# Two gates of an LSTM step with their weights stationary instead of their state

### What is the reference?

```python
def step(carry, xw_t):                       # LSTM; xw_t = x_t @ Wx + b
    prev_h, prev_c = carry
    a = xw_t + prev_h @ Wh
    i, f, o = (sigmoid(a[:, n * H:(n + 1) * H]) for n in range(3))
    g = tanh(a[:, 3 * H:])
    next_c = f * prev_c + i * g
    next_h = o * tanh(next_c)
...
def step(carry, wx_t):                       # spiking layer
    ut = a * (ut - st) + (1.0 - a) * (wx_t + st @ Vz)
    st = (ut - 1.0 > 0)
```

### Which lines change?

The products of f and i stay as they were, f first, each in its own bank. For g and o the operands swap roles: the weights are stationary, in pieces of 32 columns (g) and 64 columns (o), and the two columns of h move through them; the sums come out with the units on the partitions, and ScalarE takes its tanh straight from PSUM. The scan of three elements per value is arranged anew, and one tanh on ScalarE is placed ahead of its loop.

```diff
+G_COLS, O_COLS = 32, 64
...
-        def product(ps, rows, left, w, start, lo=0, hi=HB):
+        def product(ps, rows, left, w, start, gate=0):
             for k in range(HALVES):
                 for j in range(GROUPS):
-                    last = nc.tensor.matmul(ps[C * j:C * j + rows, 0:hi - lo], left(k), w[:, k, j, lo:hi],
+                    lo = gate + HB * j
+                    last = nc.tensor.matmul(ps[C * j:C * j + rows, 0:HB], left(k), w[:, k, lo:lo + HB],
...
+        def product_unit(ps, right, w, gate, width, cols):
+            for m in range(HALVES):
+                for k in range(HALVES):
+                    for at in range(0, 128, width):
+                        lo = gate + 128 * m + at
+                        last = nc.tensor.matmul(ps[at:at + width, m, cols], w[:, k, lo:lo + width], right(k),
+                                                start=False, stop=k == HALVES - 1, skip_group_check=True)
+            return last
...
-                product(ig_ps, TALL, lambda k: h_left(s, k, TALL, at), wh_sb, False, *I)
-                product(ig_ps, TALL, lambda k: h_left(s, k, TALL, ROWS + at), wh_sb, False,
-                        *G).then_inc(ig_summed, 1)
-                product(f_ps, ROWS, lambda k: h_left(s, k, ROWS, at), wh_sb, False, *F).then_inc(f_summed, 1)
-                product(o_ps, ROWS, lambda k: h_left(s, k, ROWS, at), wh_sb, False, *O).then_inc(o_summed, 1)
+                product(f_ps, ROWS, lambda k: h_left(s, k, at), wh_sb, False, F).then_inc(f_summed, 1)
+                product(i_ps, ROWS, lambda k: h_left(s, k, at), wh_sb, False, I).then_inc(i_summed, 1)
+                for ps, gate, width, summed in ((g_ps, G, G_COLS, g_summed), (o_ps, O, O_COLS, o_summed)):
+                    product_unit(ps, lambda k: h_of(s)[:, k, :], wh_sb, gate, width,
+                                 slice(at, at + BATCH)).then_inc(summed, 1)
...
-            for ps, unit, summed, ready in ((ig_ps, igt_ps, ig_summed, igt_ready),
-                                            (f_ps, ft_ps, f_summed, ft_ready)):
+            for ps, unit, summed, ready in ((f_ps, ft_ps, f_summed, ft_ready),
+                                            (i_ps, it_ps, i_summed, it_ready)):
                 dve.wait_ge(summed, t + 1)
                 nc.vector.transpose(unit, ps[:, 0:HB]).then_inc(ready, 1)
-            dve.wait_ge(ig_ready, t + 1)
-            nc.vector.scalar_tensor_tensor(out=by_half(scan_add[:, :, 2]), in0=gates_ig[:, :, 0, :],
-                                           scalar=1.0, in1=gates_ig[:, :, 1, :], op0=ALU.add,
-                                           op1=ALU.mult).then_inc(scan_ready, 1)
-            dve.wait_ge(scan_ready, 3 * (t + 1))
+
+            dve.wait_ge(forget_parts, 2 * (t + 1))
+            nc.vector.scalar_tensor_tensor(out=scan_add[:, :, 2], in0=tf[:, :], scalar=1.0, in1=c_half[:, :],
+                                           op0=ALU.add, op1=ALU.mult).then_inc(scan_parts, 1)
+
+            dve.wait_ge(scan_parts, 3 * (t + 1))
...
             dve.wait_ge(o_ready, t + 1)
-            nc.vector.transpose(ot[:, :], o_rows).then_inc(h_parts, 1)
...
-            nc.vector.tensor_scalar(scan_add[:, :, 0:2], scan[:, :, 2:3].to_broadcast([128, KB, 2]),
-                                    0.5, None, ALU.mult).then_inc(scan_ready, 1)
+            nc.vector.tensor_scalar(c_half[:, :], scan[:, :, 2], 0.5, None, ALU.mult).then_inc(forget_parts, 1)
...
-                act.wait_ge(igt_ready, t + 1)
-                nc.scalar.activation(
-                    gates_ig[:, :, :, :].rearrange("p k g b -> p (k g) b"),
-                    igt_ps.rearrange("p (m r) -> p m r", r=ROWS)[:, :, BATCH * s:BATCH * (s + 1)],
-                    ACT.Tanh, scale=0.5).then_inc(ig_ready, 1)
                 act.wait_ge(ft_ready, t + 1)
-                nc.scalar.activation(by_half(scan_mul[:, :, 1]), batch_rows(ft_ps),
-                                     ACT.Tanh, scale=0.5).then_inc(scan_ready, 1)
+                nc.scalar.activation(by_half(tf[:, :]), batch_rows(ft_ps),
+                                     ACT.Tanh, scale=0.5).then_inc(forget_parts, 1)
+                act.wait_ge(it_ready, t + 1)
+                nc.scalar.activation(by_half(scan_add[:, :, 1]), batch_rows(it_ps),
+                                     ACT.Tanh, scale=0.5).then_inc(scan_parts, 1)
+                act.wait_ge(g_summed, t + 1)
+                nc.scalar.activation(by_half(scan_mul[:, :, 2]), g_ps[:, :, BATCH * s:BATCH * (s + 1)],
+                                     ACT.Tanh).then_inc(scan_parts, 1)
                 act.wait_ge(o_summed, t + 1)
-                nc.scalar.activation(o_rows, o_ps[:, 0:HB], ACT.Tanh, scale=0.5).then_inc(o_ready, 1)
+                nc.scalar.activation(by_half(to[:, :]), o_ps[:, :, BATCH * s:BATCH * (s + 1)], ACT.Tanh,
+                                     scale=0.5).then_inc(o_ready, 1)
...
+            act.wait_ge(cond_in, 16 * 2)
+            nc.scalar.activation(tf[:, :], cond_sb[:, :], ACT.Tanh).then_inc(table_ready, 1)
+            act.wait_ge(table_ready, 1)
             with chunk_loop(mybir.EngineType.Activation, 0) as t0:
                 act_chunk(act, t0)
```

More of the change, by code:

```diff
@@ L17 @@
 GATES = 4
-ORDER = [0, 3, 1, 2]
-ZW = GATES * HB
-I, G, F, O = ((g * HB, (g + 1) * HB) for g in range(GATES))
+F, I, G, O = (g * HID for g in range(GATES))
+ORDER = [1, 0, 3, 2]
+ZW = GATES * HID
 STEPS = 8
@@ L34 @@
 PARTS = 3
-TALL = 2 * ROWS
-PAD = TALL - BATCH
+PAD = ROWS - BATCH
 WIDE = PAD + BATCH + PAD
@@ L55, in sem @@
             return ctx.enter_context(nc.semaphore(name))
[L58 to L69, removed]
+        wx_sb = sb("wx_sb", [128, HALVES, ZW])
+        wh_sb = sb("wh_sb", [128, HALVES, ZW])
+        wt_sb = sb("wt_sb", [128, HALVES, HID])
+        v_sb = sb("v_sb", [128, HALVES, HID])
+        eye_sb = sb("eye_sb", [128, HALVES, HID])
+        noteye_sb = sb("noteye_sb", [128, HALVES, HID])
+        bias_sb = sb("bias_sb", [PARTS * C, ZW])
+        bias_rest = sb("bias_rest", [PARTS * C, ZW])
+        bias_part = sb("bias_part", [PARTS * C, 2, ZW], BF16)
+        bias_bf = sb("bias_bf", [PARTS * C, ZW], BF16)
+        ones_first = sb("ones_first", [1, ROWS])
         idle_bf = sb("idle_bf", [128, WARM_COLS], BF16)
-        ones_bf = sb("ones_bf", [PARTS * C, 3 * ROWS], BF16)
-        a_row = sb("a_row", [128, GROUPS, HB])
-        oma_row = sb("oma_row", [128, GROUPS, HB])
+        ones_bf = sb("ones_bf", [PARTS * C, ROWS], BF16)
+        a_row = sb("a_row", [128, HID])
+        oma_row = sb("oma_row", [128, HID])
         a_raw = sb("a_raw", [128, HALVES])
@@ L76, in build @@
         cond_sb = sb("cond_sb", [128, KB])
-        x_seed = sb("x_seed", [128, HALVES, 3 * ROWS])
+        x_seed = sb("x_seed", [128, HALVES, ROWS])
         x_res = sb("x_res", [128, HALVES, ROWS])
@@ L81, in build @@
         h_pad = sb("h_pad", [128, STEPS + 1, HALVES, WIDE])
-        gates_ig = sb("gates_ig", [128, HALVES, 2, BATCH])
-        ot = sb("ot", [128, HB])
+        tf = sb("tf", [128, KB])
+        c_half = sb("c_half", [128, KB])
+        to = sb("to", [128, KB])
+        scan_mul = sb("scan_mul", [128, KB, 3])
         scan_add = sb("scan_add", [128, KB, 3])
@@ L94, in build, with h_left @@
         out_unit = sb("out_unit", [128, HALVES, ROWS])
-        ig_ps, f_ps, o_ps = bank("ig_ps"), bank("f_ps"), bank("o_ps")
+        f_ps, i_ps, o_bank, g_bank = bank("f_ps"), bank("i_ps"), bank("o_ps"), bank("g_ps")
         unit_ps, ft_bank = bank("unit_ps"), bank("ft_ps")
-        igt_ps, o_rows = unit_ps[:, 0:HB], unit_ps[:, HB:2 * HB]
+        it_ps = unit_ps[:, 0:HB]
         ft_ps, c_tanh = ft_bank[:, 0:HB], ft_bank[:, 2 * HB:2 * HB + KB]
         scan = ft_bank[:, HB:HB + 3 * KB].rearrange("p (m s) -> p m s", s=3)
[L102 to L107, removed]
+        g_ps, o_ps = (b[:, 0:HALVES * ROWS].rearrange("p (k r) -> p k r", r=ROWS) for b in (g_bank, o_bank))
+        wy_ps, rec_ps = bank("wy_ps"), bank("rec_ps")
+        def h_left(slot, k, at):
+            return h_pad[:, slot, k, PAD - at:PAD - at + ROWS]
         def h_of(slot):
@@ L124, in build @@
         idle_ready = sem("idle_ready")
-        bias_scaled = sem("bias_scaled")
+        ones_ready = sem("ones_ready")
         bias_in = sem("bias_in")
@@ L128, in build @@
         bias_ready = sem("bias_ready")
+        table_ready = sem("table_ready")
         setup = sem("setup")
@@ L132, in build @@
         xr_in = sem("xr_in")
-        x_cleared = sem("x_cleared")
         seeded = sem("seeded")
-        ig_summed = sem("ig_summed")
         f_summed = sem("f_summed")
+        i_summed = sem("i_summed")
+        g_summed = sem("g_summed")
         o_summed = sem("o_summed")
-        igt_ready = sem("igt_ready")
         ft_ready = sem("ft_ready")
+        it_ready = sem("it_ready")
         o_ready = sem("o_ready")
-        ig_ready = sem("ig_ready")
-        scan_ready = sem("scan_ready")
+        forget_parts = sem("forget_parts")
```

(129 more changed lines are left out.)

### Where does the old version spend its time?

How to read it: one execution, slowest core, us unless ns; L and a number is a source line. 1 busy time by engine, 2 the same in 40 slices (tenths; PEclk the granted TensorE clock), 3 DMA queues, 4 the chain that set the end, 5 groups by cost and what they waited for, 6 DMA issues and landing times.

```text
span 2181.7 us, 219461 instructions
## 1 busy us (share of the span) xinstructions
PE 1511.7 (69%) x94280; PEld 1335.3 (61%) x94280; DVE 1802.5 (83%) x10526; ACT 781.0 (36%) x4224; POOL 560.2 (26%) x2577
## 2 busy tenths in 40 slices
PE   6766676667666666766676667666766676676665
PEld 5666666666666666666666666666666666666664
DVE  6888888888888888888888888888888888888886
ACT  2333333333333333333333333333333333333332
POOL 2222222222222222222222222222222222222222
PEclk7999999999999999999999999999999999999998
DMA  2000000000000000000000000000000000000000
GB/s 72 3 4 3 3 3 3 3 3 3 3 3 3 3 3 3 3 4 3 3 3 4 3 3 3 3 3 3 3 3 3 3 3 3 3 3 3 3 3 3
DMA packets 73104, 10.22 MB, mean 5 GB/s; under 512 B 72096, under 2 KB 72224, under 8 KB 72832
## 3 DMA queue, kind: packets, MB, share of 16 engines
q1 hardware_dynamic: 72544, 9.46, 2.7%
q10 hardware_dynamic: 544, 0.53, 0.1%
HBM read 7.87 MB, written 2.10 MB: 5 GB/s over the span
## 4 chain that ended last, share of the span: by engine, by line
DVE 38%; PE 30%; ACT 22%; issue 9%; ACTq 1%; DMA 0%; SPq 0%; POOLq 0%; POOL 0%; DVEq 0%
PE ig_ps L163 29%; DVE unit_ps L237 11%; DVE ft_ps L237 10%; DVE ft_ps L243 9%; ACT L314 7%; ACT ft_ps L324 7%; DVE h_pad L255 7%; ACT ft_ps L319 7%; ACT gates_ig L314 1%; DVE scan_add L239 1%; ACTq L463 1%; DMA wh_sb<-wh 0%; PE rec_ps L163 0%; PE f_ps L163 0%; DVE wh_sb L499 0%
## 5 line engine op out<-in xcount | busy, mean ns | idle before, releaser
L163 PE MATMUL ig_ps<-wh_sb,h_pad 128*32 128x64 f32 x32768 | 670.3, 222 | 653.5 <-DVE h_pad L255 651.8
L163 PEld LDWEIGHTS ig_ps<-wh_sb,h_pad 128*32 128x32 f32 x32768 | 510.9, 110 | 821.4 <-DVE h_pad L255 819.5
L314 ACT ACTIVATE gates_ig<-unit_ps 128x8 f32<-128x8 f32 x1024 | 182.1, 178 | 1153.6 <-DVE unit_ps L237 1152.2
L328 POOL TENSOR_TENSOR decay<-u,a_unit 128x4 f32<-128x4 f32 x1024 | 206.2, 201 | 1312.3 <-DVE u L226 1297.2
L163 PE MATMUL rec_ps<-v_sb,spikes 128*2 128x64 f32 x16416 | 419.9, 220 | 6.7 <-DVE spikes L229 6.7
L163 PE MATMUL o_ps<-wh_sb,h_pad 128*16 128x64 f32 x16384 | 419.0, 220 | 1.6 <-issue 1.6
L163 PE MATMUL f_ps<-wh_sb,h_pad 128*16 128x64 f32 x16384 | 418.9, 220 | 1.4 <-issue 1.4
L237 DVE STREAM_TRANSPOSE unit_ps<-ig_ps 128x64 f32<-128x64 f32 x1024 | 271.4, 265 | 152.4 <-PE ig_ps L163 42.3
L163 PEld LDWEIGHTS o_ps<-wh_sb,h_pad 128*16 128x16 f32 x16384 | 293.4, 97 | 2.7 <-issue 2.7
L163 PEld LDWEIGHTS f_ps<-wh_sb,h_pad 128*16 128x16 f32 x16384 | 293.3, 97 | 0.8 <-issue 0.8
L163 PEld LDWEIGHTS rec_ps<-v_sb,spikes 128*2 128x2 f32 x16416 | 280.9, 85 | 9.0 <-DVE spikes L229 9.0
(11 more groups left out here) (72 smaller groups left out, 1303.6 us busy)
## 6 DMA issues: line engine op xcount, KB each, us to landing
x_seed<-x SPq DMA_DIRECT2D x128, 16.0 KB, 2.1
x_res<-x SPq DMA_DIRECT2D x128, 16.0 KB, 1.7
out<-out_unit SPq DMA_DIRECT2D x128, 16.0 KB, 1.4
wx_sb<-wx SPq DMA_DIRECT2D x1, 1024.0 KB, 6.9
wh_sb<-wh SPq DMA_DIRECT2D x1, 1024.0 KB, 9.0
bias_sb<-bias ACTq DMA_DIRECT2D x1, 384.0 KB, 3.2
wt_sb<-wt SPq DMA_DIRECT2D x1, 256.0 KB, 8.9
v_sb<-v SPq DMA_DIRECT2D x1, 256.0 KB, 9.1
```

The lines of the kernel that those rows point to most:

```text
L163: last = nc.tensor.matmul(ps[C * j:C * j + rows, 0:hi - lo], left(k), w[:, k, j, lo:hi], start=start and k == 0, stop=k == HALVES - 1, ski ...
L314: nc.scalar.activation(gates_ig[:, :, :, :].rearrange("p k g b -> p (k g) b"), igt_ps.rearrange("p (m r) -> p m r", r=ROWS)[:, :, BATCH * ...
L328: nc.gpsimd.tensor_tensor(decay[:, :], u[:, :], a_unit[:, :], ALU.mult).then_inc(decay_ready, 1)
```

### What were the times without the change?

| what | before |
|---|---|
| time, median of three runs | 2183.45 us |
| the profiled execution: its own time | 2183.55 us |
| its span in the trace | 2181.7 us |
| TensorE busy (matmuls) | 1511.7 us, 69% |
| TensorE busy (weight loads) | 1335.3 us, 61% |
| VectorE busy | 1802.5 us, 83% |
| ScalarE busy | 781.0 us, 36% |
| GpSimd busy | 560.2 us, 26% |
| chain that ended last, by engine | VectorE 38%, TensorE 30%, ScalarE 22%, issue 9% |
| granted TensorE clock, mean | 0.99 |

### Did it help?

Slower: a run takes 56.6% more time than it did.

| what | before | after |
|---|---|---|
| time, median | 2183.43 us | 3419.91 us (3417.45 to 3420.13) |
| ratio, 95% interval | | 1.566 (1.5633 to 1.5687) |
| span of the profiled execution | 2181.7 us | 3415.6 us |
| granted TensorE clock, mean | 0.99 | 0.502 |
| TensorE busy (matmuls) | 69% | 98% |

A forecast was written before the change was run, and what follows sets the result against it. It took one chain per time step, h to h, 1024 times, as the bound, not any engine's total. From 2183 it took 113 us (shorter steps) and 26 us (table load), giving 2044; predicted 2045 us, between 1970 and 2115.

The forecast's parts named there:

- f's 0.41 us: TensorE, each step: f's products alone ahead of the first transposition take 0.41 us, against 0.70 for i and g together.
- the sentence on the other side: Strongest way to slower: g's and o's loads don't overlap, or the granted clock falls; about 2400 us, slower given 0.16.
- a drop: TensorE's granted clock falls with so little data moved; time about 2400 us, within the 0.16 for slower.
- a late sum of o: Loads don't overlap, o's sum comes some 0.4 us late every step, holding ScalarE's queue; about 2400 us, within 0.16.
- o just ahead of the tanh of c: TensorE to ScalarE, each step: if weight loads overlap across column groups, o's sum is done just before c's tanh.
- the prediction had 1.95: Chain of one time step, h to h: 1.95 us, 0.11 less than before, or 113 us in all.
- The seeding of the sums: Once per chunk: seeding may take back part of the 26 us gained from the table load.
- the table load: ScalarE, once per eight-step chunk: 1.28 us load moved outside the loop, gaining 0.2 us for each of 128 chunks, 26 us.
- f's transposition starts 0.75 us after h (0.77 was forecast): VectorE, each step: behind the spikes, f's transposition can start about 0.77 us after h rather than 0.94.
- from the end of i's transposition to h: End of each step's chain: 0.63 us as before, plus about 0.05 for g's tanh, between i's tanh and the scan.

### Why was the prediction wrong?

**The main cause is TensorE's clock.** The changed kernel ran at 1.2 GHz from about 11 us on (mean granted clock 0.502, against 0.99 before), because with both gates turned half of a step's products move two columns instead of 64, and this stream doesn't hold the upper level (with o turned back and g alone moving two columns, the clock was 0.986). With nothing changed but 64 columns moved through the same weights, zeros but for two, the clock was 0.995 and the time fell from 3419.91 to 2556.58 us. With the kernel's own two columns, lifted to full clock by products of zeros once per chunk, the clock fell back to half within about 10 us, with TensorE idle for 0.51 us at most at a time, less than the 0.64 us that the kernel before waits in every step at full clock. At half clock an ordinary step takes 2.99 us, at full clock, in the steps behind those products of zeros, 2.07.

**The size of it.** A chunk of eight steps took 26.46 us from h to h in the changed kernel. At full clock it would be 18.0 us by the steps that ran at full clock behind these products of zeros (3.27 for the first of a chunk, 2.32 for the second, 2.07 for each of the other six). The difference, 8.46 us over 128 chunks, is about 1083 us of the 1236 lost. That is an estimate, as no run held the changed kernel at full clock from end to end; a run that tried, with one product of zeros per step, stayed at half clock and took 3840.32 us.

**The step that failed: durations at full clock were carried over.** The prediction took f's 0.41 us and all else from rows at a granted clock of 0.99, and asked only in the sentence on the other side whether the clock would stand, with about 2400 us for a drop as for a late sum of o. The drop was named and under-priced. f alone went from 0.41 to 0.63 us, and TensorE, which had waited 0.64 us per step for h (653.5 us in all), became the engine on which the chain ran for 86% of the span: f, i, g and o one after the other, 2.38 us of a 2.99 us step. VectorE was busy for 48% of the span, so what the change saved there no longer counted.

**"o just ahead of the tanh of c" was wrong by 0.1 us even at full clock.** The prediction expected o's sum to be ready just before ScalarE turns to the tanh of c, if the loads overlapped. At full clock o's 16 loads of 64 columns and their products take 0.63 us, and ScalarE's tanh of o stands in its queue ahead of the tanh of c, which then starts 0.12 us after the scan's end. The step came to 2.07 us, where the prediction had 1.95 and the kernel before 2.06. So the swap of o gained nothing in these steps either (with o put back a step takes 1.98), although a transposition of 0.25 us is gone from VectorE.

**The seeding of the sums was mis-sized.** The prediction counted 26 us gained from the table load and let the seeding take back "part". The load did go (one in the run, not 128). But the seeding of g and o has the same wide loads and runs ahead of the next chunk's first products. At full clock it takes 1.61 us (1.02 in the kernel before) and starts 0.23 us before the h that those products wait for (0.70 before): the first two steps of a chunk then take 3.27 + 2.32 - 2 x 2.07 = 1.45 us more than two others, where the kernel before has 2.29 - 2.06 = 0.23 more. Over 128 chunks that is 156 us lost, again an estimate. With 1083 for the clock that makes 1239 us, beside the 1236 lost; both terms come from the same few steps, so the sum is no check of its own.

**What held.** With o alone put back to rows and the rest of the change kept, the kernel took 2152.83 us (a single run, beside 2185.22 for the kernel before), at a clock of 0.986. There f's transposition starts 0.75 us after h (0.77 was forecast), behind the spikes, and a step takes 1.98 us (1.95 was forecast) although the transposition of o is back on the chain; from the end of i's transposition to h it is 0.78 us, not 0.68. The reading of VectorE's queue and of f was sound. The gain is small, 32 us or 1.5%: 0.08 us a step makes 84 us, and the first two steps of a chunk, which take 0.60 us more than two others against 0.23 in the kernel before, give 47 of them back.

The Trainium skill, page "TensorE: Matmul & The Clock Gate", section "What's actually happening", says that the clock is low by default and that activity releases it. The traces agree that it rises with work (0.50 to 1.00 at 38 us in the kernel before). The profile's busy share isn't a measure of that activity here, for 98% busy went with a clock of 0.502 and 69% with 0.99.

### What carries over to other kernels?

Before a swap of moving and stationary operands is priced, ask what it leaves moving: if TensorE spends its time on weight loads with a few columns behind each, price every product of the kernel, also the unchanged ones, at the lower clock as well. Read the granted clock of a run before any busy share, and look in the trace for where it fell and rose and what ran ahead of that. And when a gate is taken off one engine's queue, look where its result lands in the next engine's: o left VectorE and stopped ScalarE's queue instead.

### What had not been expected of the hardware

- The kernel before runs from about 11 to 38 us at half clock as well, with 64 columns in every product, and rises only behind the first unbroken stretch of products. How long it would have stayed low without that stretch isn't shown.
- Moving 64 columns instead of two through the same weights costs little at full clock: a step takes 2.30 us with 64 and 2.07 with two, 11% for 32 times the data in g and o.
- Code has a size: with o's weights in pieces of 32 columns the run had 296272 instructions instead of 258376, the instruction queue moved 18.87 MB instead of 0.23, TensorE stood still for about 1 us in most steps, and the kernel took 4408.25 us. That the one causes the other is inferred.
